# A recommendation kernel on one core: 126 tiles gathered by GpSimd and two fetched by SyncE, where it was 127 and one, and the register loads without range assertions

## Chip, cores and metric

One NeuronCore of one Trainium2 chip runs the whole program. The metric is the device time of one execution in microseconds (us), as a median of several executions.

## What is computed

The model is an attention unit over a behaviour history. `x` has 16,384 rows of 201 ids; the last id is the query, the 200 ahead of it are behaviours. Each id picks a row of 64 floats in the table `emb`.

```python
behaviors = x[:, :-1]
mask = (behaviors > 0).astype(jnp.float32)[..., None]
query = emb[x[:, -1]]
ub = emb[behaviors] * mask
...
feat = jnp.concatenate([q, ub, q - ub, q * ub], axis=-1)
h = dice(feat @ au_W1 + au_b1, au_a1)
h = dice(h @ au_W2 + au_b2, au_a2)
score = h @ au_W3 + au_b3
interest = (ub * score * mask).sum(axis=1)
```

`dice` normalizes over the whole batch of 16,384 rows. A small network on `interest` and `query` gives the output. So each of the 200 positions needs 16,384 table rows of 256 bytes, fetched by id.

## The kernel before

The program goes through the 200 positions one after the other, in a hardware loop of 100 turns with two positions each (`par` 0 and 1). The batch is laid out as 128 partitions by 128 tiles, so one tile is one table row in each of 128 partitions. The rows of a position stand in `rows[:, par]`, one of two buffers.

- **GpSimd** (L275 to L283) gathers tiles 0 to 126 of a position: one indirect DMA per tile (L281), with the 128 row numbers read from `ids_ok`. Ahead of each position it waits for `rows_free` (the buffer has been used up) and `ids_ready`.
- **SyncE** (L236 to L258) fetches the last tile, number `SP_TILE`. It waits for `ids_ready`, issues the load of the ids of two positions later (L241) and a DMA that brings the last tile's 128 ids into one partition, `sp_ids` (L246), then waits for `rows_free` (L249) and for `sp_ids` (L250). Then come 8 groups of 16 rows. A group is one load of 16 ids into 16 registers (L252, a TENSOR_LOAD), two instructions per id that assert its range (FUSED_REGOPS and SEQ_ASSERT, L252 too), and for each row two short register instructions and a DMA of 256 bytes whose source address comes from the register (L257).
- **TensorE** takes a position in 16 chunks of 8 tiles: it transposes the chunk (L293) and projects it (L331, L333). For chunks 0 to 14 it waits for GpSimd's tiles only, for chunk 15 for GpSimd's seven tiles and for SyncE's eight groups.
- **ScalarE and VectorE** copy the transposes, multiply by the query, form the batch statistics, the gates and the weighted sum into `interest`. VectorE clamps the ids (L512) and, behind the last use of a position's rows, raises `rows_free` (L629).

The order on each engine is written out by hand; the engines meet by semaphores. After the last position a network on TensorE and ScalarE ends the program (L385 to L408).

Of the kernel before, what the change touches and what calls it, by code (L numbers as in the profile page):

```python
# [21 lines left out]
I32 = mybir.dt.int32  # L22
# [3 lines left out]
P = 128  # L26
EPS = 1e-9
COLS = 512
CHUNK_TILES = 8
SP_GROUP = 16  # L30
LOOKAHEAD = 2


def din_kernel(nc, ids, emb, au_W1, au_b1, au_a1, au_W2, au_b2, au_a2, au_W3, au_b3,
               mlp_W1, mlp_b1, mlp_W2, mlp_b2, mlp_W3, mlp_b3, identity, same32, same16, out):
    V, D = emb.shape
    B = out.shape[0] * out.shape[1]
    S = ids.shape[0] - 1 - LOOKAHEAD
    TILES = B // P
# [9 lines left out]
    N2 = K2 * COLS  # L49
    WIDE = 2 * COLS  # L50
    RING = 3
    SP_TILE = TILES - 1
    UNBIAS = float(B) / float(B - 1)
    assert 2 * D == P and 4 * H1 == P and 8 * H2 == P and S % 2 == 0

    with ExitStack() as ctx:
        def sb(name, shape, dt=F32):
            return ctx.enter_context(nc.sbuf_tensor(name, shape, dt))
# [4 lines left out]
        def sem(name):  # L63
            return ctx.enter_context(nc.semaphore(name))
# [5 lines left out]
        rows = sb("rows", [P, 2, TILES, D])  # L70
# [9 lines left out]
        prodT = sb("prodT", [P, RING, COLS])  # L80
        ids_raw = sb("ids_raw", [P, 2, TILES], I32)
        ids_ok = sb("ids_ok", [P, 2, TILES], I32)
        sp_ids = sb("sp_ids", [1, 2, P], I32)
        query_ids = sb("query_ids", [P, 2, TILES], I32)
        ident = sb("ident", [P, P])
        same1 = sb("same1", [P, P])
# [62 lines left out]
        gathered = [[sem(f"gathered{p}_{c}") for c in range(CHUNKS)] for p in range(2)]  # L149
        sp_ids_ready = [sem(f"sp_ids_ready{p}") for p in range(2)]  # L150
        sp_begun = sem("sp_begun")
        sp_gathered = [[sem(f"sp_gathered{p}_{g}") for g in range(P // SP_GROUP)] for p in range(2)]
        chunk_turned = sem("chunk_turned")
        chunk_copied = sem("chunk_copied")
        chunk_times_query = sem("chunk_times_query")
# [34 lines left out]
        def column(v):  # L190
            return v.rearrange("(p a) -> p a", a=1)
# [3 lines left out]
        @block.sync  # L195
        def _(sp):
            nonlocal n_consts

            def const(dst, src):
                nonlocal n_consts  # L200
                sp.dma_start(dst, src).then_inc(consts_loaded, 16)
                n_consts += 1


            sp.dma_start(query_ids[:, 0, :], ids[S]).then_inc(query_ids_loaded, 16)
            for s in range(2):
                sp.dma_start(ids_raw[:, s, :], ids[s]).then_inc(ids_loaded[s], 16)
            const(ident[:, :], identity)
            const(same1[:, :], same32)
            const(same2[:, :], same16)  # L210
            with nc.allow_non_contiguous_dma(reason="biases, one value in a partition"):
                for n in range(4):
                    const(b1[n * H1:(n + 1) * H1, :], column(au_b1))
                for n in range(8):
                    const(b2[n * H2:(n + 1) * H2, :], column(au_b2))
                const(b3[:, :], column(au_b3).to_broadcast([P, 1]))
                const(alphas[:, 0:1], column(au_a1).to_broadcast([P, 1]))
                const(alphas[:, 1:2], column(au_a2).to_broadcast([P, 1]))
                for par in range(2):
                    const(m_b1[par * M1:(par + 1) * M1, :], column(mlp_b1))  # L220
                    const(m_b2[par * M2:(par + 1) * M2, :], column(mlp_b2))
                const(m_b3[:, :], column(mlp_b3).to_broadcast([P, 1]))
                sp.wait_ge(cleared, 1)
                for par in range(2):
                    q = slice(par * D, (par + 1) * D)
                    const(wparts[q, :, par * H1:(par + 1) * H1], au_W1.rearrange("(k d) c -> d k c", d=D))
                    const(m_w1i[q, par * M1:(par + 1) * M1], mlp_W1[0:D, :])
                    const(m_w1q[q, par * M1:(par + 1) * M1], mlp_W1[D:2 * D, :])
                    const(m_w2[par * M1:(par + 1) * M1, par * M2:(par + 1) * M2], mlp_W2)
                    const(m_w3[par * M2:(par + 1) * M2, par:par + 1], mlp_W3)  # L230
                for n in range(4):
                    const(w2[n * H1:(n + 1) * H1, n * H2:(n + 1) * H2], au_W2)
                for n in range(8):
                    const(w3[n * H2:(n + 1) * H2, n:n + 1], au_W3)
            sp.wait_ge(table_ready, 32)
            with sp.Fori(0, S // 2) as i:  # L236
                for par in range(2):
                    s = 2 * i + par

                    sp.wait_ge(ids_ready, s + 1)  # L240
                    sp.dma_start(ids_raw[:, par, :], ids[s + LOOKAHEAD]).then_inc(ids_loaded[par], 16)  # L241

                    with nc.allow_non_contiguous_dma(reason="one id in a partition"):
                        sp.dma_start(sp_ids[:, par, :], ids_ok[:, par, SP_TILE:SP_TILE + 1]  # L246
                                     ).then_inc(sp_ids_ready[par], 16)
                    sp.wait_ge(rows_free, s + 1)
                    sp.wait_ge(sp_ids_ready[par], 16 * i + 16)  # L249
                    sp.sem_inc(sp_begun, 1)  # L250
                    for g in range(P // SP_GROUP):
                        _, row_ids = nc.values_load_multi_w_load_instructions(  # L252
                            sp_ids[0:1, par, g * SP_GROUP:(g + 1) * SP_GROUP],
                            engines=[mybir.EngineType.SP], min_val=0, max_val=V - 1)
                        for n, row_id in enumerate(row_ids):
                            lane = g * SP_GROUP + n
                            sp.dma_start(rows[lane:lane + 1, par, SP_TILE, :],  # L257
                                         masked_emb[bass.ds(row_id, 1), :]).then_inc(sp_gathered[par][g], 16)  # L258
            sp.wait_ge(result_ready, 1)
            sp.dma_start(out, result[:, :]).then_inc(stored, 16)  # L260
            sp.wait_ge(stored, 16)
            for par in range(2):
                sp.wait_ge(ids_loaded[par], 16 * (S // 2 + 1))

        @block.gpsimd
        def _(pool):
# [8 lines left out]
            with nc.Fori(0, S // 2, engines=[mybir.EngineType.Pool], hint_back_edge=True) as i:  # L275
                for par in range(2):
                    pool.wait_ge(rows_free, 2 * i + par + 1)  # L277
                    pool.wait_ge(ids_ready, 2 * i + par + 1)
                    pool.sem_inc(gather_begun, 1)  # L279
                    for t in range(SP_TILE):  # L280
                        pool.indirect_dma_start(rows[:, par, t, :], None, masked_emb,  # L281
# [4 lines left out]
        def _(pe):  # L286
# [3 lines left out]
            def turn(src, c):  # L290

                for r in range(PAIRS):
                    last = pe.transpose(turned[:, c % 2, r * P:(r + 1) * P],  # L293
                                        src[:, 2 * r:2 * r + 2, :].rearrange("p t d -> p (t d)"), ident[:, :])
                return last

            def chunk_rows(x, c):
                return x[:, CHUNK_TILES * c:CHUNK_TILES * (c + 1), :]
# [23 lines left out]
            def step(i, par):  # L322
                s = 2 * i + par

                def projection(c):
                    pe.wait_ge(chunk_copied, s * CHUNKS + c + 1)
                    g = c % 2
                    if g == 0 and c >= 4:
                        pe.wait_ge(z1_ready, s * K1 + c // 2 - 1)
                    z = z1_ps[g * D:(g + 1) * D, (c // 2) % 2, :]  # L330
                    pe.matmul(z, w_row[:, :], featT[:, c % RING, :], start=True, stop=False)  # L331
                    pe.wait_ge(chunk_times_query, s * CHUNKS + c + 1)
                    pe.matmul(z, w_prod, prodT[:, c % RING, :], start=False, stop=True  # L333
                              ).then_inc(chunk_projected, 1)

                for c in range(CHUNKS):
                    if c < CHUNKS - 1:
                        pe.wait_ge(gathered[par][c], (i + 1) * (16 * CHUNK_TILES))
                    else:
                        pe.wait_ge(gathered[par][c], (i + 1) * (16 * (CHUNK_TILES - 1)))  # L340
                        for q in sp_gathered[par]:
                            pe.wait_ge(q, (i + 1) * (16 * SP_GROUP))
                    if c >= 2:
                        pe.wait_ge(chunk_times_query, s * CHUNKS + c - 1)
                    turn(chunk_rows(rows[:, par, :, :], c), c).then_inc(chunk_turned, 1)
                    if c >= 1:
                        projection(c - 1)
# [31 lines left out]
            with pe.Fori(0, S // 2) as i:  # L379
                for par in range(2):  # L380
                    step(i, par)
# [280 lines left out]
```

## Time and profile before

| | |
|---|---|
| median of 3 runs | 32002.37 us (32002.34 to 32006.21) |
| the profiled execution: its span, first to last instruction | 32004.1 us |
| the profiled execution: device time beside the span | not recorded apart; the span is used as its time |
| busy: TensorE matmul / VectorE / ScalarE / GpSimd | 47% / 34% / 22% / 75% |
| DMA moved | 895.03 MB, 28 GB/s |

Busy shares count only what an engine executes; register, semaphore and DMA-issuing instructions are not in them, so SyncE has no share at all and its work is read from its queue (SPq). The chain of waits follows the last instruction back to what released it, step by step; its "issue" is time in which an engine waited for nothing that the profile shows. A time from a row of the timeline is counted from the start of the span.

### The profile page before, as it was taken

What the parts mean: (1) busy time and instruction counts of PE and PEld (TensorE: products, weight loads), DVE (VectorE), ACT (ScalarE), POOL (GpSimd) and SP (SyncE); (2) the same over time, 40 slices, a digit from 0 to 9 for tenths busy, and PEclk for the clock granted to TensorE, in tenths of its full rate; (3) what the DMA queues carried; (4) which work ended last, traced back from release to release, by engine and by line L of the source; (5) the groups of instructions that cost most, each with busy time, mean ns of one, the idle gap of its engine ahead of it and who ended that gap; (6) DMA issues with size and microseconds to landing.
All of it is one profiled execution on the core that took longest, in us unless ns stands there. A gap on an engine that the chain in (4) does not pass through costs nothing.

```text
span 32004.1 us, 287638 instructions
## 1 busy us (share of the span) xinstructions
PE 15166.3 (47%) x37184; PEld 6149.5 (19%) x37184; DVE 10834.3 (34%) x18224; ACT 6886.0 (22%) x9166; POOL 24086.4 (75%) x25532
## 2 busy tenths in 40 slices
PE   3444444444444444444444444444444444444445
PEld 1111112111111111111111111111111111111112
DVE  2333333333333333333333333333333333333333
ACT  1222222222222222222222222222222222222222
POOL 7777777777777777777777777777777777777776
PEclk7666666666666666666666666666666666666666
DMA  2111111111111111111111111111111111111111
GB/s 60 27 27 27 27 27 27 27 27 27 27 27 27 27 27 27 27 27 27 27 27 27 27 27 27 27 27 27 27 27 27 27 27 27 27 27 27 27 27 23
DMA packets 931280, 895.03 MB, mean 28 GB/s; under 512 B 494626, under 2 KB 521122, under 8 KB 929570
## 3 DMA queue, kind: packets, MB, share of 16 engines
q0 software_dynamic: 816896, 838.14, 13.9%
q1 hardware_dynamic: 112656, 20.51, 0.3%
q10 hardware_dynamic: 418, 25.60, 0.2%
q14 instruction: 1304, 10.68, 0.1%
q8 instruction: 6, 0.10, 0.0%
HBM read 882.32 MB, written 25.67 MB: 28 GB/s over the span
## 4 chain that ended last, share of the span: by engine, by line
POOL 75%; issue 25%; PE 0%; POOLq 0%; ACT 0%; DVE 0%; DMA 0%; DVEq 0%; ACTq 0%
POOL rows L281 75%; POOL interest L270 0%; PE score_ps L404 0%; PE stat_ps L397 0%; PE z_ps L389 0%; PE z_ps L391 0%; POOLq L275 0%; PE turned L293 0%; POOLq L279 0%; PE score_ps L376 0%; ACT turned L469 0%; PE z_ps L365 0%; POOLq L277 0%; PE z_ps L331 0%; DMA rows<-masked_emb,ids_ok 0%
## 5 line engine op out<-in xcount | busy, mean ns | idle before, releaser
L281 POOL DMA_INDIRECT rows<-masked_emb,ids_ok x25400 | 23965.3, 944 | 7743.0 <-issue 7743.0
L559 DVE TENSOR_TENSOR prodT<-turned,queryT 128x512 f32<-128x512 f32 x3200 | 2192.9, 690 | 16272.1 <-ACT featT L443 16272.1
L293 PE MATMUL turned<-ident,rows 128*128 128x128 f32 x12800 | 3055.4, 387 | 9225.5 <-DMA rows<-masked_emb,ids_ok 9224.3
L443 ACT ACTIVATE featT<-turned 128x512 f32<-128x512 f32 x3200 | 1899.5, 597 | 21778.6 <-PE turned L293 21777.5
L333 PE MATMUL z_ps<-prodT,wparts 128*64 128x512 f32 x6400 | 4494.2, 825 | 3602.0 <-DVE prodT L559 3602.0
L331 PE MATMUL z_ps<-featT,w_row 128*64 128x512 f32 x6400 | 5087.0, 929 | 56.8 <-ACT featT L443 56.8
L293 PEld LDWEIGHTS turned<-ident,rows 128*128 128x128 f32 x12800 | 2060.6, 197 | 12637.1 <-DMA rows<-masked_emb,ids_ok 11021.1
L621 DVE TENSOR_TENSOR z_ps<-rows,score_ps 128x512 f32<-128x512 f32 x3200 | 2207.3, 695 | 1129.1 <-ACT score_ps L480 1032.1
L333 PEld LDWEIGHTS z_ps<-prodT,wparts 128*64 128x64 f32 x6400 | 1205.8, 196 | 6664.9 <-DVE prodT L559 4033.1
L365 PE MATMUL z_ps<-gate,w 128*64 128x512 f32 x3200 | 1602.2, 980 | 1587.8 <-DVE gate L588 1086.4
L612 DVE TENSOR_TENSOR interest<-interest,z_ps 128x512 f32<-128x512 f32 x3200 | 2162.1, 681 | 0.0
L376 PE MATMUL score_ps<-w,hidden 128*128 128x8 f32 x6400 | 1399.2, 362 | 1086.3 <-DVE hidden L588 1086.3
L376 PEld LDWEIGHTS score_ps<-w,hidden 128*128 128x128 f32 x6400 | 1380.3, 332 | 1103.3 <-DVE hidden L588 1103.3
L588 DVE TENSOR_TENSOR gate<-turned,hidden 128x512 f32<-128x512 f32 x1600 | 1106.5, 692 | 1297.1 <-ACT turned L469 1257.5
L546 DVE TENSOR_TENSOR hidden<-z_ps,query_part 128x512 f32<-128x512 f32 x1600 | 1091.2, 682 | 282.5 <-PE z_ps L333 282.5
L469 ACT ACTIVATE turned<-gate,alphas,one_minus 128x512 f32<-128x512 f32 x1600 | 1178.3, 766 | 10.8
L553 DVE BATCH_NORM_STATS2 stats<-hidden 128x6 f32<-128x512 f32 x1600 | 1075.8, 683 | 0.0
L331 PEld LDWEIGHTS z_ps<-featT,w_row 128*64 128x64 f32 x6400 | 825.9, 183 | 988.6 <-issue 765.4
L456 ACT ACTIVATE gate<-hidden,shift,rstd 128x1024 f32<-128x1024 f32 x800 | 964.6, 1229 | 2.6
L365 PEld LDWEIGHTS z_ps<-gate,w 128*64 128x64 f32 x3200 | 370.7, 197 | 2524.3 <-DVE gate L588 1579.3
L588 DVE TENSOR_TENSOR hidden<-turned,hidden 128x512 f32<-128x512 f32 x800 | 553.2, 692 | 845.1 <-ACT turned L469 840.5
L599 DVE BATCH_NORM_STATS2 stats<-hidden 128x6 f32<-128x512 f32 x800 | 534.5, 689 | 423.4 <-ACT hidden L476 423.4
(57 smaller groups left out, 4450.5 us busy)
## 6 DMA issues: line engine op xcount, KB each, us to landing
rows<-masked_emb SPq DMA_DIRECT2D x25600, 0.2 KB
rows<-masked_emb,ids_ok POOLq DMA_INDIRECT x25400, 2.4
masked_emb<-emb ACTq DMA_DIRECT2D x1, 25000.0 KB
ids_raw<-ids SPq DMA_DIRECT2D x202, 64.0 KB, 1.8
sp_ids<-ids_ok SPq DMA_DIRECT2D x200, 0.5 KB
interest<-emb,query_ids POOLq DMA_INDIRECT x128
same<-same SPq DMA_DIRECT2D x2, 64.0 KB
b<-au_b SPq DMA_DIRECT2D x8, 0.1 KB
```

The source lines that it names most:

```text
L281: pool.indirect_dma_start(rows[:, par, t, :], None, masked_emb, bass.IndirectOffsetOnAxis(ids_ok[:, par, t:t + 1], 0)).then_inc(gathered[p ...
L293: last = pe.transpose(turned[:, c % 2, r * P:(r + 1) * P], src[:, 2 * r:2 * r + 2, :].rearrange("p t d -> p (t d)"), ident[:, :])
L331: pe.matmul(z, w_row[:, :], featT[:, c % RING, :], start=True, stop=False)
L333: pe.matmul(z, w_prod, prodT[:, c % RING, :], start=False, stop=True).then_inc(chunk_projected, 1)
L365: mm = pe.matmul(z2_ps[half * D:(half + 1) * D, (k // 2) % 2, :], w2[:, :], gate1[:, k * COLS:(k + 1) * COLS], start=True, stop=True)
L376: mm = pe.matmul(dst, gate2[:, n * P:(n + 1) * P], w3[:, :], start=True, stop=True)
L443: act.activation(featT[:, c % RING, :], turned[:, c % 2, :], ACT.Copy).then_inc(chunk_copied, 1)
L469: act.activation(turned[:, k % 2, :], gate[:, q], ACT.Identity, bias=alphas[:, n:n + 1], scale=one_minus[:, n:n + 1]).then_inc(gate_ready[ ...
L559: dve.tensor_tensor(prodT[:, c % RING, :], turned[:, c % 2, :], queryT[:, c * COLS:(c + 1) * COLS], ALU.mult).then_inc(chunk_times_query, 1)
L588: dve.tensor_tensor(gate[:, q], turned[:, k % 2, :], z[:, q], ALU.mult).then_inc(h_ready[n], 1)
L612: dve.tensor_tensor(interest[:, t, :], interest[:, t, :], z2_ps[:, c % 2, :].rearrange("p (t d) -> p t d", d=D), ALU.add).then_inc(interes ...
L621: dve.tensor_tensor(z2_ps[:, c % 2, :].rearrange("p (t d) -> p t d", d=D), rows[:, par, t, :], score_ps[:, t].rearrange("p (t a) -> p t a" ...
```

## The change

`SP_TILES = 2` makes SyncE fetch tiles 126 and 127 of each position, and GpSimd gather tiles 0 to 125. SyncE has 16 groups of 16 rows instead of 8; a group now covers both tiles of 8 partitions. The register load gets an argument that leaves out the range assertions (VectorE clamps every id in any case). TensorE waits, ahead of chunk 15, for six tiles of GpSimd and for 16 groups of SyncE.

```diff
+SP_TILES = 2
...
-    SP_TILE = TILES - 1
+    SP_TILE = TILES - SP_TILES
+    SP_GROUPS = SP_TILES * P // SP_GROUP
...
-        sp_ids = sb("sp_ids", [1, 2, P], I32)
+        sp_ids = sb("sp_ids", [1, 2, P * SP_TILES], I32)
...
-                        sp.dma_start(sp_ids[:, par, :], ids_ok[:, par, SP_TILE:SP_TILE + 1]
+                        sp.dma_start(sp_ids[:, par, :], ids_ok[:, par, SP_TILE:TILES]
                                      ).then_inc(sp_ids_ready[par], 16)
...
-                    for g in range(P // SP_GROUP):
+                    for g in range(SP_GROUPS):
                         _, row_ids = nc.values_load_multi_w_load_instructions(
                             sp_ids[0:1, par, g * SP_GROUP:(g + 1) * SP_GROUP],
-                            engines=[mybir.EngineType.SP], min_val=0, max_val=V - 1)
+                            engines=[mybir.EngineType.SP], min_val=0, max_val=V - 1,
+                            skip_runtime_bounds_check_because="VectorE clamps every id to the table")
                         for n, row_id in enumerate(row_ids):
-                            lane = g * SP_GROUP + n
-                            sp.dma_start(rows[lane:lane + 1, par, SP_TILE, :],
+                            lane, t = divmod(g * SP_GROUP + n, SP_TILES)
+                            sp.dma_start(rows[lane:lane + 1, par, SP_TILE + t, :],
                                          masked_emb[bass.ds(row_id, 1), :]).then_inc(sp_gathered[par][g], 16)
...
-                        pe.wait_ge(gathered[par][c], (i + 1) * (16 * (CHUNK_TILES - 1)))
+                        pe.wait_ge(gathered[par][c], (i + 1) * (16 * (CHUNK_TILES - SP_TILES)))
```

On SyncE's queue, from the loop's start to the first rows of the first group, before (the register instructions read ISA here; those at L252 are the assertions):

```order
L241 DMA ids_raw<-ids 128x128
L246 DMA sp_ids<-ids_ok 1x128x1
L249 ISA
L252 TENSOR_LOAD sp_ids
L252 ISA x32
L257 ISA
L257 DMA rows<-masked_emb 1x64
```

And the same place of the changed kernel, whose lines are numbered a little higher:

```order
L243 DMA ids_raw<-ids 128x128
L248 DMA sp_ids<-ids_ok 1x128x2
L251 ISA
L254 TENSOR_LOAD sp_ids
L260 ISA
L260 DMA rows<-masked_emb 1x64
```

The 32 assertion instructions of each group are gone, and the fetch of ids brings two per partition.

On GpSimd's queue, the loop over two positions, before:

```order
L275 ISA
L281 DMA rows<-masked_emb,ids_ok 128x64 x127
L277 REGISTER_ALU
L281 DMA rows<-masked_emb,ids_ok 128x64 x127
L275 REGISTER_ALU
```

And of the changed kernel:

```order
L278 ISA
L284 DMA rows<-masked_emb,ids_ok 128x64 x126
L280 REGISTER_ALU
L284 DMA rows<-masked_emb,ids_ok 128x64 x126
L278 REGISTER_ALU
```

One gather of each position has left GpSimd's queue; nothing else stands there.

## Rows read from the trace of the kernel before

**Rows 1.** The page: span, and busy time of each engine.

```profile
span 32004.1 us, 287638 instructions
PE 15166.3 (47%) x37184; PEld 6149.5 (19%) x37184; DVE 10834.3 (34%) x18224; ACT 6886.0 (22%) x9166; POOL 24086.4 (75%) x25532
```

**Rows 2.** The page: the chain that ended last, by engine.

```profile
POOL 75%; issue 25%; PE 0%; POOLq 0%; ACT 0%; DVE 0%; DMA 0%; DVEq 0%; ACTq 0%
```

**Rows 3.** Waits of GpSimd: total us, times, longest us.

```profile
POOL rows L281 <- issue: 7743.0, 25400, 0.3
```

**Rows 4.** The gathers, whole run: ns min/median/max, first and last start.

```profile
L281 POOL DMA_INDIRECT rows<-masked_emb,ids_ok x25400: 940/944/997, 166.1 to 31873.1; - x199
```

**Rows 5.** Timeline of GpSimd: gathers 1 and 43, then gathers 1 and 69.

```profile
15078.80 0.94 POOL L281 DMA_INDIRECT rows<-masked_emb,ids_ok  x1 [0.30 <-issue]
...
15131.22 0.94 POOL L281 DMA_INDIRECT rows<-masked_emb,ids_ok  x1 [0.30 <-issue]
...
15141.20 0.94 POOL L281 DMA_INDIRECT rows<-masked_emb,ids_ok  x1 [0.31 <-issue]
...
15226.11 0.95 POOL L281 DMA_INDIRECT rows<-masked_emb,ids_ok  x1 [0.30 <-issue]
```

**Rows 6.** Timeline of SyncE's queue over one position and the next.

```profile
15077.48 0.50 SPq L246 DMA_DIRECT2D sp_ids<-ids_ok  x1
15137.29 91.12 SPq L257 DMA_DIRECT2D rows<-masked_emb  x128
15236.78 0.36 SPq L241 DMA_DIRECT2D ids_raw<-ids  x1
15237.19 0.52 SPq L246 DMA_DIRECT2D sp_ids<-ids_ok  x1
15296.51 90.86 SPq L257 DMA_DIRECT2D rows<-masked_emb  x128
```

**Rows 7.** SyncE's queue by line, in stretches: loop end, then a position's start.

```profile
L236 SPq COMPARE_BRANCH  x1: 58/58/58, 15228.6 to 15228.6; - x1
L236 SPq FUSED_REGOPS  x1: 56/56/56, 15231.6 to 15231.6; - x1
...
L252 SPq TENSOR_LOAD <-sp_ids x1: 1132/1132/1132, 15131.6 to 15131.6; - x1
```

**Rows 8.** Lines 252 and 257 of SyncE's queue: first row instructions, then the next load and assertions.

```profile
L257 SPq FUSED_REGOPS  x7: 37/37/42, 15137.1 to 15139.7; - x7
...
L252 SPq FUSED_REGOPS  x16: 147/147/157, 15145.0 to 15148.8; - x16
L252 SPq SEQ_ASSERT  x16: 18/18/18, 15145.2 to 15149.0; - x16
L252 SPq TENSOR_LOAD <-sp_ids x1: 1225/1225/1225, 15143.7 to 15143.7; - x1
...
L257 SPq DMA_DIRECT2D rows<-masked_emb x25600: 219/225/353, 110.9 to 31716.7; - x199
```

**Rows 9.** Waits of SyncE: us in total, times, longest us.

```profile
SPq L250 <- DVEq L629: 5226.2, 99, 53.6
SPq L249 <- DVEq L629: 5221.4, 99, 53.6
SPq L241 <- DVE ids_ok L512: 1279.8, 198, 30.2
...
SPq L250 <- DMA sp_ids<-ids_ok: 8.1, 2, 6.5
```

**Rows 10.** VectorE's queue, `rows_free` raised twice, 15000 to 15400 us.

```profile
L629 DVEq EVENT_SEMAPHORE  x2: 21/21/21, 15131.5 to 15290.5; - x2
```

**Rows 11.** Timeline of TensorE: the transpose of chunk 15 of the position fetched above.

```profile
15387.09 1.12 PE L293 MATMUL turned<-ident,rows 128*128 128x128 f32 x4 [4.05 <-DMA rows<-masked_emb,ids_ok]
```

**Rows 12.** The chain in order of time, behind the last gather.

```profile
31873.07 2.45 DMA rows<-masked_emb,ids_ok
```

**Rows 13.** TensorE by stretch near the end: busy (instructions), granted clock, DMA share, GB/s.

```profile
31905.00:31921.00 16.00, 8.58 (x38) 0.50 0.00 0
...
31937.00:31953.00 16.00, 16.00 (x50) 1.00 0.00 0
31953.00:31969.00 16.00, 16.00 (x50) 1.00 0.00 1
...
31985.00:32004.00 19.00, 16.69 (x71) 0.50 0.01 3
```

More of the change, by code:

```diff
@@ L151, in din_kernel @@
         sp_begun = sem("sp_begun")
-        sp_gathered = [[sem(f"sp_gathered{p}_{g}") for g in range(P // SP_GROUP)] for p in range(2)]
+        sp_gathered = [[sem(f"sp_gathered{p}_{g}") for g in range(SP_GROUPS)] for p in range(2)]
         chunk_turned = sem("chunk_turned")
```

## Prediction

> **What bounds the kernel now.** I read the busy shares first. GpSimd leads with 75%, TensorE has 47%, VectorE 34% [rows 1]; the missing quarter of GpSimd must be explained before it can be called the bound. The chain of waits does that: it is GpSimd for 75% and "issue" for 25%, and everything else rounds to zero [rows 2]. The waits of GpSimd say what that issue is: 25,400 gathers with 0.3 us ahead of each, 7743 us in all, and no wait for another engine or a DMA [rows 3]. So GpSimd runs gather behind gather from the first at 166.1 us to the last at 31873.1 us [rows 4]. The pitch, start to start, is (31873.1 - 166.1) / 25,399 = 1.2484 us. It holds over the back edges of the loop too, since they lie inside that mean. A position costs 127 x 1.2484 = 158.5 us. The rest of the program is 166.1 us ahead and 32004.1 - 31873.1 = 131.0 us behind.
>
> SyncE runs beside this. It fetches its tile from 15131.6 us (the first register load [rows 7]) to 15228.4 us (15137.29 + 91.12 [rows 6]), 96.8 us of 158.5. Ahead of that it waits for `rows_free`, up to 53.6 us each time [rows 9]. The rows it fetched by 15228.4 are first asked for at 15387.09 [rows 11], where TensorE had been waiting for GpSimd's DMA. SyncE is early by 159 us.
>
> **The change part by part.**
>
> *One gather fewer per position.* 200 positions, one pitch each: 200 x 1.2484 = 249.7 us off the chain. Which duration to take matters. A gather's own row reads 944 ns [rows 4], and 0.3 us of issue goes with each [rows 3]; both leave with the instruction, so the pitch is the price. By 944 ns alone it would be 188.8 us, and I take that as the small end: it holds if the 0.3 us belonged to something that stays. Nothing in the queue stays in its place.
> The Trainium skill's "Perfetto Trace Analysis" (section "GPSIMD Engine Instruction") says that such a span shouldn't be trusted and that instructions there are timed by the spacing of their starts. By that rule the sum is 249.7 us, by the span 188.8 us; the rows side with the spacing, as 25,399 pitches fill the time between first and last start.
>
> *SyncE's work, doubled in rows.* A group without assertions: the first row's register instruction starts at 15137.1, the next group's load at 15143.7 ends by 15145.0 [rows 8]. That is 7.9 us for 16 rows and one load of 16 ids, about 0.41 us a row and 1.3 us a load. The assertions ran from 15145.0 to 15149.0 and one gap more, 4.1 us a group. Test of the split: 8 x (7.9 + 4.1) = 96.0 us against 96.8 seen. After: 16 x 7.9 = 126.4 us. The edit adds 8 x 7.9 = 63.2 us and removes 8 x 4.1 = 32.8 us, 30 us more in all.
> What hides it is SyncE's own idle time. Follow one position: `rows_free` is raised at 15131.5 [rows 10], the groups end at 15131.6 + 126.4 = 15258.0. Then the back edge, at every second position, 3.0 us [rows 7], and the two DMAs of ids, some 0.9 us (from 15236.78 to the end of the second at 15237.71 [rows 6]). VectorE's ids, which SyncE awaited until 15236.7 before, are ready by then. That makes 15262. The ids then have to land in `sp_ids`; the only visible wait for that was 6.5 us at most [rows 9], before it lay under `rows_free`. So SyncE is ready at 15268.5 at the latest. The next `rows_free` came at 15290.5 [rows 10], and comes 1.25 us sooner now: 15289.2. Twenty us of cover are left. If the cover were gone, SyncE's cycle of about 126.4 + 1.5 (half of the back edge) + 0.9 + 6.5 = 135.3 us would have to beat GpSimd's new 126 x 1.2484 = 157.3 us; it does, by 22 us. Cost: nothing.
>
> *The load of ids for two positions later* (L241) stands behind the groups on SyncE's queue and goes out at about 15261 instead of 15236.8. Its reader, VectorE's clamp, comes a position and a half later; nobody waits.
>
> *`sp_ids` with 256 values.* The issue took 0.50 us for 128 [rows 6]. Bounds: nothing, or another 0.5 us; hidden both ways.
>
> *Eight more semaphore waits on TensorE ahead of chunk 15,* all long met: SyncE's last row is issued at 15258 and asked for near 15386, 128 us later. A semaphore instruction on VectorE's queue takes 21 ns [rows 10], eight of them 0.2 us, under an idle of 4.05 us [rows 11]. Nothing; at the very last position it could show once.
>
> *Chunk 15 has six gathers.* Chunk 15 comes one pitch sooner behind chunk 14, 7.5 us instead of 8.7; TensorE idled 4.05 us there [rows 11], so 2.8 us of idle remain.
>
> *Does more traffic by SyncE slow the gathers?* While SyncE was silent, 42 pitches took 15131.22 - 15078.80, 1.2481 us each. While it issued rows, 68 pitches took 15226.11 - 15141.20, 1.2487 us each [rows 5]. The difference, 0.6 ns, is at the limit of reading. SyncE's active share goes from 61% (96.8 of 158.5) to 80% (126.4 of 157.3), and its issuing is denser, as the assertions are gone: of an active stretch 66% (7.9 of 12.0) was loads and rows, now all is. Row-issuing share doubles from 40% to 80%. Cost: 25,200 x 0.4 x 0.6 to 1 ns, 6 to 10 us at most, and zero at the other end. I take zero and keep 10 us for the range.
>
> *The end.* Behind the last gather come 2.45 us of DMA [rows 12] and then the last position's statistics and the network, 131.0 us. Nothing in it changes. TensorE's granted clock does step there between 0.50 and 1.00 of 2.4 GHz [rows 13], and the new period shifts when: the 32 us at full clock in these rows, if they were granted the lower level, would last up to 32 us longer; the last 19 us at 0.50 could be up to 10 us shorter. I take no shift.
>
> **Sum,** against the profiled execution: 32004.1 - 249.7 = 31754.4 us. That execution lies 1.7 us above the median of the runs, so the median should be 32002.4 - 249.7 = 31752.7 us, 0.78% less.
>
> **The rivals.**
>
> *Nothing is gained, since both engines feed the same transfers.* If DMA were what paces the gathers, moving 128 rows from one issuer to the other would leave the position at 158.5 us and the time at 32002. For it: the gathers follow each other with a constant gap that no row explains. Against it: the chain has DMA at 0% [rows 2], the kernel moves 28 GB/s, and the pitch is 1.248 us whether SyncE adds transfers or not [rows 5].
> The Trainium skill's "DMA: Bandwidth & Descriptors" (section "Issuing engines are not separate DMA queues") has this rule: starting DMAs from several engines saves only the time that a sequencer needs to start them, usually a small part. By the rule's usual case the time would be 32002 us; by its exception, where starting is what costs, 31753. The trace shows the exception.
>
> *SyncE becomes the bound (the slower side).* The place is the wait on `rows_free`; it decides when SyncE's cycle passes 157.3 us, and the kernel is slower than before beyond 158.5. From 135.3 that is 22 us over 256 rows, 0.09 us more per row than the 0.41 of now. The worst case is that the time at the assertions isn't theirs but register work that the next instructions then wait for: 16 x 12.0 + 8.9 = 201 us a position, 200 x 201 + 111 (the first row's DMA starts at 110.9 [rows 8]) + 131 = 40,440 us. For it: one row DMA took 353 ns, half more than the median of 225 [rows 8]. Against it: the median row is what nearly all are, and 147 ns was each assertion's own register instruction.
>
> *The gathers slow by contention, enough to matter.* If the pitch rises by the whole difference between the longest and the median gather, 53 ns [rows 4], at the row-issuing share added, 0.4, the cost is 25,200 x 0.4 x 0.053 = 534 us, and the time 32,290 us. The gain is gone from 1.2484 x 127 / 126 = 1.2583 us, 10 ns more per gather; 0.6 ns was seen [rows 5].
>
> **How the numbers follow.** The forecast, GpSimd's chain shorter by 200 pitches, has 0.93. No gain: 0.03. SyncE as the bound, to any degree: 0.02. Contention beyond the 10 us taken: 0.02, half of that still faster. The range is from the bounds of the forecast's own terms: below, the end at a better clock and a pitch 0.3 ns shorter (8 us), together 31753 - 18 = 31735; above, 32 us of clock and 10 us of contention, 31753 + 42 = 31795. The end by 944 ns a gather, 31814, and the rivals lie outside; the range leaves out no more than 2 in 10. A measurement here tells 0.2%, 64 us, from no change. Faster 0.94, same 0.04, slower 0.02.
>
> **What would show each step.** Right: 25,200 gathers with a pitch of 1.248 us, first start near 166 and last near 31624; the chain again GpSimd and issue; SyncE's 256 rows in some 125 us, its next wait on `rows_free` about 20 to 26 us instead of 53; no assertion left; chunk 15 waiting for GpSimd's DMA. Wrong: a pitch above 1.250 (contention), a chain that runs through SyncE's row DMAs, SyncE not waiting for `rows_free` at all, or an end longer than 131 us.

## The result and the profile after

The changed kernel takes 31754.75 us (31754.44 to 31754.9), against 32002.72 for the kernel before. The ratio is 0.9922, 95% interval 0.9908 to 0.9936: 248 us or 0.78% less. The forecast was 31753.

The page of the changed kernel, with the busy shares and the chain by engine:

```profile
span 31752.8 us, 315438 instructions
PE 15158.0 (48%) x37184; PEld 6131.5 (19%) x37184; DVE 10835.3 (34%) x18224; ACT 6887.0 (22%) x9166; POOL 23897.9 (75%) x25332
...
POOL 75%; issue 25%; PE 0%; POOLq 0%; ACT 0%; DVE 0%; DMA 0%; DVEq 0%; ACTq 0%
```

Nothing in the shape has changed against [rows 1, 2]: GpSimd's gathers and the issue between them are still the whole chain; only their number is smaller. The waits of GpSimd and its gathers over the whole run (ns min/median/max, first and last start):

```profile
POOL rows L284 <- issue: 7683.8, 25200, 0.3
```

```profile
L284 POOL DMA_INDIRECT rows<-masked_emb,ids_ok x25200: 940/944/997, 166.1 to 31625.4; - x199
```

The first gather starts where it did [rows 4], the last 247.7 us sooner. The mean pitch is (31625.4 - 166.1) / 25,199 = 1.24843 us, against 1.24836 before. That difference, 0.08 ns, is 1.9 us over all gathers.

SyncE's queue over one position and the next, and its waits (us in total, times, longest):

```profile
15016.77 126.09 SPq L260 DMA_DIRECT2D rows<-masked_emb  x256
15145.87 0.36 SPq L243 DMA_DIRECT2D ids_raw<-ids  x1
15146.29 0.51 SPq L248 DMA_DIRECT2D sp_ids<-ids_ok  x1
15175.04 126.04 SPq L260 DMA_DIRECT2D rows<-masked_emb  x256
```

```profile
SPq L252 <- DVEq L632: 2704.3, 99, 29.0
SPq L251 <- DVEq L632: 2658.4, 99, 29.0
...
SPq L252 <- DMA sp_ids<-ids_ok: 9.0, 2, 7.6
```

256 rows take 126.1 us where 128 took 91.1 [rows 6]. The wait on `rows_free` is 27.1 us in the mean ((2704.3 + 2658.4) / 198) where it was 52.8 [rows 9]. The wait for VectorE's ids (L241 in [rows 9], 6.5 us a position) is gone: SyncE now comes to it after the ids are ready. So half of its slack is used up and the other half still covers everything. SyncE's row instructions over the run, and its register loads:

```profile
L260 SPq DMA_DIRECT2D rows<-masked_emb x51200: 219/225/360, 105.5 to 31499.7; - x200
```

```profile
L254 SPq TENSOR_LOAD <-sp_ids x3200: 1132/1228/1435, 104.1 to 31491.8; - x189
```

The median row is 225 ns as in [rows 8], although there are twice as many. Line 254 has no assertion instruction left. TensorE at chunk 15:

```profile
15426.73 1.09 PE L296 MATMUL turned<-ident,rows 128*128 128x128 f32 x4 [3.94 <-DMA rows<-masked_emb,ids_ok]
```

It still waits for GpSimd's DMA there, as in [rows 11], and not for SyncE's. The end of the chain, and TensorE's granted clock in three stretches of it (busy, instructions, clock, DMA share, GB/s):

```profile
31625.45 2.39 DMA rows<-masked_emb,ids_ok
```

```profile
31656.00:31672.00 16.00, 8.22 (x38) 0.50 0.00 0
...
31688.00:31704.00 16.00, 16.00 (x50) 1.00 0.00 1
...
31734.00:31752.80 18.80, 16.42 (x70) 0.50 0.01 3
```

The clock steps as in [rows 13]: half of 2.4 GHz, then full, then half again at the very end. From the last gather to the end it is 31752.8 - 31625.4 = 127.4 us, against 131.0.

### The profile page after: what moved, and what is told of

Same layout as the page of the kernel before. It is cut to its first block, busy times and chain, and to the rows that moved or that the text cites. A ratio compares the mean times of both kernels' runs of the same rounds, so it can differ in the third digit from the quotient of the medians.

```text
span 31752.8 us, 315438 instructions
## 1 busy us (share of the span) xinstructions
PE 15158.0 (48%) x37184; PEld 6131.5 (19%) x37184; DVE 10835.3 (34%) x18224; ACT 6887.0 (22%) x9166; POOL 23897.9 (75%) x25332
## 4 chain that ended last, share of the span: by engine, by line
POOL 75%; issue 25%; PE 0%; POOLq 0%; ACT 0%; DVE 0%; DMA 0%; DVEq 0%; ACTq 0%
POOL rows L284 75%; POOL interest L273 0%; PE score_ps L407 0%; PE stat_ps L400 0%; PE z_ps L392 0%; PE z_ps L394 0%; POOLq L278 0%; PE turned L296 0%; POOLq L282 0%; PE score_ps L379 0%; ACT turned L472 0%; PE z_ps L368 0%; POOLq L280 0%; DMA rows<-masked_emb,ids_ok 0%; PE z_ps L334 0%
## 5 line engine op out<-in xcount | busy, mean ns | idle before, releaser
L556 DVE BATCH_NORM_STATS2 stats<-hidden 128x6 f32<-128x512 f32 x1600 | 1075.7, 683 | 0.0
```

## The experiments

### The assertions alone

```diff
-SP_TILES = 2
+SP_TILES = 1
```

> The changed kernel with one tile for SyncE again, so 127 gathers a position; only the range assertions are gone. Theory (GpSimd's 25,400 pitches of 1.248 us set the time, SyncE is cover): 32003 us, as before, with SyncE's stretch shorter, 8 x 7.9 = 63 us instead of 96. Rival (the assertions themselves held something up): some of the 248 us gained appears here, in the extreme all of it, 31755.

Measured: 32005.61 us, ratio 1.000 (0.9991 to 1.001). SyncE's stretch, from the timeline of its queue, shrank from 91 us to:

```profile
15132.61 62.46 SPq L260 DMA_DIRECT2D rows<-masked_emb  x128
```

The time that SyncE no longer spends on assertions it spends waiting for VectorE's ids, 7842.7 us in all where it was 1279.8 [rows 9]; its waits for `rows_free` are as long as before, and so is the whole. Leaving the assertions out is worth nothing by itself. This run also explains the end of the program. Its gathers are those of the kernel before, and the last starts at 31872.8:

```profile
L284 POOL DMA_INDIRECT rows<-masked_emb,ids_ok x25400: 940/944/997, 166.0 to 31872.8; - x199
```

Yet its span is 32000.3 us, an end of 127.5. Its ten runs lie in two bunches, 32001.7 to 32002.4 and 32005.6 to 32005.8. So the end of 131.0 us in the profiled execution of before was one of two ends that the same program shows, some 3.5 us apart, and no property of the kernel.

Where those 3.5 us lie can be read from the two profiled ends, before and changed. Behind the last gather, the statistics of the last chunk (L553, L556) start after 8.59 us (31881.66 - 31873.07) and after 7.34 us (31632.79 - 31625.45). The longest stretch of the network takes 22.00 and 19.80 us. Together that is 3.45 of the 3.6 us. The lines of that stretch, and TensorE's busy time and granted clock in the first 4 us of it and in the last chunk, before:

```profile
31974.29 22.00 PE score_ps L404 x112
```

```profile
31974.30:31978.30 4.00, 4.00 (x29) 0.77 0.02 4
31877.00:31881.00 4.00, 4.00 (x8) 0.52 0.00 0
```

And of the changed kernel:

```profile
31725.22 19.80 PE score_ps L407 x112
```

```profile
31725.20:31729.20 4.00, 4.00 (x38) 1.00 0.02 4
31629.40:31633.40 4.00, 2.75 (x8) 0.83 0.00 0
```

So the two ends differ in when TensorE's granted clock changes between its levels of 1.2 and 2.4 GHz: it rose later in the last chunk and fell sooner in the network. TensorE was busy throughout the 4 us of the network in both executions; what makes the clock fall sooner in one of them isn't shown.

### One gather fewer, with nothing in its place

Tile 126 is never fetched and stays zero: this part of the sum is left out.

```diff
-                    for t in range(SP_TILE):
+                    for t in range(SP_TILE - 1):
...
-                        pe.wait_ge(gathered[par][c], (i + 1) * (16 * (CHUNK_TILES - 1)))
+                        pe.wait_ge(gathered[par][c], (i + 1) * (16 * (CHUNK_TILES - 2)))
...
+            dve.memset(rows[:, :, SP_TILE - 1, :], 0.0)
```

> The kernel before with one gather fewer and nothing in its place: tile 126 is never fetched and stays zero, so this part of the sum is left out. SyncE keeps one tile with assertions. Theory: the same as the changed kernel, 31755 us within 5; then SyncE's second tile costs nothing. Rival (SyncE's doubled rows slow the gathers by some part of the 10 us that the prediction kept): this run is faster than the changed kernel by up to 10 us. Rival (the transfers pace the gathers): also about 31755, with 25,600 row transfers fewer, so this run doesn't tell it apart.

Measured: 31754.6 us (31752.32 to 31756.57), ratio 0.9923 (0.9906 to 0.9939). It is the changed kernel's time, within the scatter of a few us. (Two of its four executions have the longer end; the two with the shorter one, 31752.32 and 31753.01, lie 2.0 us below the four of the changed kernel, which all have the shorter.) The gathers of this run:

```profile
L281 POOL DMA_INDIRECT rows<-masked_emb,ids_ok x25200: 940/944/991, 166.0 to 31623.5; - x199
```

The last one starts 1.9 us sooner than in the changed kernel; both have 127.4 us behind it. So SyncE's second tile costs at most about 2 us of slower gathers, and the 248 us are the gather's alone. This run leaves 25,600 row transfers out, so it can't tell whether transfers or starts are what costs; the changed kernel can, as it moves the same rows as the kernel before.

### The assertions put back on two tiles

```diff
-                            engines=[mybir.EngineType.SP], min_val=0, max_val=V - 1,
-                            skip_runtime_bounds_check_because="VectorE clamps every id to the table")
+                            engines=[mybir.EngineType.SP], min_val=0, max_val=V - 1)
```

> The changed kernel with the assertions put back. Theory: a group is 12.0 us again, 16 of them 192 us, with the two fetches of ids 193 to 201 us a position against 157.3 of GpSimd, so SyncE is the bound: 38,900 to 40,440 us, GpSimd waiting for rows_free. Rival (the assertions cost less than their rows read, or overlap with the issue of rows): under 38,000 us, down to 31755 if they cost nothing.

Measured, one run: 39764.72 us. The waits of SyncE and of GpSimd:

```profile
SPq L252 <- DMA sp_ids<-ids_ok: 313.5, 200, 7.1
```

```profile
POOL rows L283 <- DVEq L631: 7892.0, 194, 43.5
POOL rows L283 <- issue: 7624.5, 25006, 0.5
```

SyncE no longer waits for `rows_free` at all; its only wait left in the loop is the landing of the ids, 1.6 us each time. GpSimd now waits for the buffer, 194 times, 7892 us, and the chain is SyncE's:

```profile
SPq 70%; issue 29%; DMA 1%; PE 0%; ACT 0%; DVE 0%; DVEq 0%; ACTq 0%
```

SyncE's stretch of 256 rows is 187.8 us against 126.1 without assertions:

```profile
20075.04 187.81 SPq L259 DMA_DIRECT2D rows<-masked_emb  x256
```

That is 61.7 us for the 15 groups that lie inside the stretch, 4.1 us a group, as the split of the prediction had it. The leaving out of the assertions, worth nothing above, is here what makes the second tile possible. Each half of the change needs the other: 8,010 us lie between this run and the changed kernel.

### Three tiles

```diff
-SP_TILES = 2
+SP_TILES = 3
```

> The changed kernel with three tiles for SyncE, 125 gathers. Theory: 24 groups of 7.9 us are 190 us, plus 1.5 to 9 us for the loop and the ids, 191 to 199 us a position: 38,500 to 40,000 us, with SyncE as the bound. Rival (SyncE's 0.4 us a row holds only while it has idle time to catch up): more than 40,000. Rival (SyncE isn't tied to anything and the gain goes on): 31505 us, one more 250 us off.

Measured, one run: 39281.31 us. SyncE's rows start at 106.7 and end at 39152.9 us, 195.2 us a position; GpSimd waits for the buffer again:

```profile
L260 SPq DMA_DIRECT2D rows<-masked_emb x76800: 219/225/340, 106.7 to 39152.9; - x200
```

```profile
POOL rows L284 <- DVEq L632: 7663.7, 194, 44.1
```

The row is still 225 ns. SyncE's rate stays what it was; there is just too much of it. 24 groups of 7.97 us (the changed kernel's 127.5 us over 16) are 191.3, and some 4 us of loop and ids give the 195.2.

### Part of a gather moved: 96 rows, then 64

GpSimd gathers the first `LANES` rows of tile 125, SyncE fetches the rest in further groups. The second run has `LANES = 64`.

```diff
+LANES = 96
...
-                        pool.indirect_dma_start(rows[:, par, t, :], None, masked_emb,
-                                                bass.IndirectOffsetOnAxis(ids_ok[:, par, t:t + 1], 0)
+                        n = LANES if t == SP_TILE - 1 else P
+                        pool.indirect_dma_start(rows[0:n, par, t, :], None, masked_emb,
+                                                bass.IndirectOffsetOnAxis(ids_ok[0:n, par, t:t + 1], 0)
...
+                            if g >= SP_MAIN:
+                                lane, t = LANES + (g - SP_MAIN) * SP_GROUP + n, -1
```

> The changed kernel with 96 of 128 rows of tile 125 gathered by GpSimd and the other 32 fetched by SyncE in two more groups; 126 gathers a position still. SyncE then has 18 groups of 7.9 us, 143 us and some 4 us for loop and ids, against 157.3. If a gather's pitch goes by its rows, one gather costs 0.94 us instead of 1.25: 62 us less, 31692. If the pitch is a fixed cost per instruction: 31755, no change. Rival (SyncE is at its limit before the count of groups says so): above 31755.

Measured: 31755.51 us (31751.94 to 31762.77), ratio 0.9922 (0.9905 to 0.9938): no gain over the changed kernel. The gather of 96 rows in the timeline of GpSimd, between full ones:

```profile
15109.53 0.94 POOL L291 DMA_INDIRECT rows<-masked_emb,ids_ok  x1 [0.30 <-issue]
15110.78 0.92 POOL L291 DMA_INDIRECT rows<-masked_emb,ids_ok  x1 [0.30 <-issue]
15112.00 0.95 POOL L291 DMA_INDIRECT rows<-masked_emb,ids_ok  x1 [0.30 <-issue]
15113.26 0.94 POOL L291 DMA_INDIRECT rows<-masked_emb,ids_ok  x1 [0.31 <-issue]
```

It costs 1.22 us instead of 1.25, and the gather behind it 1.26. A quarter of the rows is worth 0.03 us at most; the price is the instruction's. The gathers over the run:

```profile
L291 POOL DMA_INDIRECT rows<-masked_emb,ids_ok x25200: 911/944/998, 166.2 to 31630.5; - x199
```

SyncE had 18 groups here and still waited some 10.6 us for `rows_free`.

> The same with 64 rows gathered and 64 more fetched: SyncE has 20 groups. The three-tile run gave 195.2 us for 24 groups, which is 8.0 us a group and some 4 us besides; 20 groups are 164 us, above GpSimd's 156.7 to 157.3. So SyncE is the bound: 200 x 164 + 107 ahead + 127 behind = 33,030 us within 150. Rival (below some rate SyncE catches up during its waits, and there are no waits): 31630 to 31755, if GpSimd still sets the time.

Measured, one run: 33032.12 us, 2 us from the number expected. With 20 groups SyncE is the bound:

```profile
SPq L256 <- DMA sp_ids<-ids_ok: 263.7, 187, 8.1
```

```profile
POOL rows L291 <- issue: 7631.0, 25023, 0.3
POOL rows L291 <- DVEq L639: 1227.5, 177, 10.8
```

The gather of 64 rows, read at a position where GpSimd didn't wait yet, costs 323.42 - 322.21 = 1.21 us, so half the rows are worth 0.04 us:

```profile
322.21 0.90 POOL L291 DMA_INDIRECT rows<-masked_emb,ids_ok  x1 [0.30 <-issue]
323.42 0.95 POOL L291 DMA_INDIRECT rows<-masked_emb,ids_ok  x1 [0.31 <-issue]
```

So SyncE's limit lies between 18 and 20 groups, where 8.0 us a group plus 4 us says it does: at 157.3 us, 19.2 groups. The changed kernel stands at 16.

### A third tile by ScalarE

ScalarE fetches tile 125 for the next position, a group of 16 rows behind each of its copies of chunks 6 to 13. SyncE brings those ids into one partition too.

```diff
+            def fetch(par, g):
+                _, row_ids = nc.values_load_multi_w_load_instructions(
+                    act_ids[0:1, par, g * SP_GROUP:(g + 1) * SP_GROUP],
+                    engines=[mybir.EngineType.Activation], min_val=0, max_val=V - 1,
+                    skip_runtime_bounds_check_because="VectorE clamps every id to the table")
+                for n, row_id in enumerate(row_ids):
+                    lane = g * SP_GROUP + n
+                    act.dma_start(rows[lane:lane + 1, par, ACT_TILE, :],
+                                  masked_emb[bass.ds(row_id, 1), :]).then_inc(act_gathered[par][g], 16)
...
-                    for t in range(SP_TILE):
+                    for t in range(ACT_TILE):
```

> The changed kernel with a third tile fetched by register address on ScalarE's queue, one group of 16 rows behind each of its copies of chunks 6 to 13, a position ahead; GpSimd gathers 125 tiles. Theory (only the number of gathers sets the time, as long as each issuer has idle time): 31755 - 200 x 1.248 = 31505 us. ScalarE's copy of a chunk may come up to 8 us late, within the 10 us between chunks. Rival (the copies come too late, TensorE and VectorE slide behind the gathers, and rows_free comes after GpSimd wants it): 31,600 and more. Rival (ScalarE and SyncE share what issues DMAs, so SyncE's rows slow down): SyncE's row rises above 225 ns and, beyond 157 us a position, SyncE is the bound again, above 31755.

Measured: 31507.75 us (31506.82 to 31511.52), ratio to the kernel before 0.9845 (0.9829 to 0.9862). It beats both kernels; against the changed one it is 247 us less. The rows of both queues:

```profile
L269 SPq DMA_DIRECT2D rows<-masked_emb x51200: 219/225/353, 107.4 to 31257.9; - x200
...
L459 ACTq DMA_DIRECT2D rows<-masked_emb x25728: 213/213/543, 194.6 to 31373.4; - x200
L296 POOL DMA_INDIRECT rows<-masked_emb,ids_ok x25000: 940/944/984, 166.1 to 31378.9; - x199
```

SyncE's row is 225 ns as ever, and ScalarE's median is 213 ns in this trace both while SyncE issues rows and while it issues none. So the two queues don't slow each other in the median. The pitch of the gathers is (31378.9 - 166.1) / 24,999 = 1.24856 us. ScalarE's copies came late some of the time (2242 us of its idle stood behind its own issue of DMAs) and the chain is still GpSimd's, so it cost nothing.

### A fourth tile, split between both

```diff
+ACT_LANES = 96
...
-                    if ACT_FIRST <= c < ACT_FIRST + ACT_GROUPS:
+                    if c >= ACT_FIRST:
                         fetch(1 - par, c - ACT_FIRST)
+                    elif c < ACT_GROUPS - ACT_AHEAD:
+                        fetch(par, ACT_AHEAD + c)
```

> The third-tile version with a fourth tile off GpSimd: 96 rows of tile 124 by ScalarE (14 groups of 16 rows a position, behind chunks 6 to 15 for the next position and 0 to 3 for its own), 32 by SyncE (18 groups). GpSimd gathers 124 tiles. Theory: 31508 - 249.7 = 31258 us; SyncE needs some 148 of 154.8 us a position (18 groups in 142 us, three fetches of ids, loop and landing), ScalarE 14 x 7.4 + 34 = 138 us. Rival (SyncE or ScalarE has no idle time left and GpSimd waits for rows_free): 31,300 us and more, with a wait of GpSimd on VectorE's semaphore in the profile.

Measured: 31352.8 us (31343.18 to 31357.57), ratio to before 0.9798 (0.9781 to 0.9814). It is the fastest version here, 155 us below the third-tile one, but 95 us above what was expected. The rival's sign is hardly there, as GpSimd waits for the buffer 8 times and 2.4 us in all, but its cause is: the chain has left GpSimd and runs through ScalarE's queue. GpSimd's waits and gathers, the chain, and what ScalarE waited for:

```profile
POOL rows L306 <- DVEq L683: 2.4, 8, 0.3
```

```profile
L306 POOL DMA_INDIRECT rows<-masked_emb,ids_ok x24800: 940/944/992, 166.0 to 31131.4; - x199
```

```profile
ACTq 42%; issue 19%; DVE 15%; PE 12%; ACT 12%; POOL 0%; DVEq 0%; DMA 0%; POOLq 0%
```

```profile
ACT featT L487 <- issue: 16811.8, 2398, 7.4
ACT featT L487 <- PE turned L318: 3875.0, 502, 15.7
```

2398 of its 3200 copies stand behind ScalarE's own issue of rows, and no transpose of the loop waits for a gather's DMA. The profiled execution is the fastest of the four, 31343.18 us, with a span of 31341.3. Its last gather is 6 us later than 24,799 pitches of 1.2484 give. The rest is behind it: 31341.3 - 31131.4 = 209.9 us. ScalarE's first instructions of the last position's statistics (a table load and a square root):

```profile
31221.02 1.28 ACT L503 ACT_TABLE_LOAD   x1 [7.06 <-issue]
31222.32 0.26 ACT L503 ACTIVATE std<-stat_ps,eps 128x1 f32<-128x1 f32 x1
```

And the same square root in the kernel before, whose table load was done long ahead of it:

```profile
31885.12 0.26 ACT L451 ACTIVATE std<-stat_ps,eps 128x1 f32<-128x1 f32 x1 [6.50 <-PE stat_ps L355]
```

In the fourth-tile version it starts 90.9 us behind the last gather (31222.3 - 31131.4), where it was 12.0 (31885.1 - 31873.1). These 78.9 us are the whole difference between 209.9 and the 131.0 of the kernel before. ScalarE isn't late only at the end. The table load of the first position already starts 61.6 us behind that position's last gather (381.2 - 319.6), that of the last one 89.6 us; the lag grows in the last third of the run. From first to last, a position takes ScalarE (31221.0 - 381.2) / 199 = 154.97 us and GpSimd (31131.4 - 319.6) / 199 = 154.83. So ScalarE with what it waits for is as slow as GpSimd, and the two buffers hide its lag until there is no next position. The expectation had 138 us for it; it left out the wait for TensorE's transposes, 3875.0 / 200 = 19.4 us a position, with which its sum is some 157. The longest come at the start of a position, while VectorE is still busy with the weighted sum of the one before and TensorE waits for it. GpSimd's eight waits all come after 28,486 us, when the lag has used up the slack. A fifth tile moved to ScalarE in this way should gain nothing; that wasn't run.

## Why the prediction was right

*The bound, and the price of a gather.* Right. The chain is GpSimd and issue as before, and 200 gathers fewer move the last one by 247.7 us. That the 0.3 us of issue leaves with its instruction (249.7 us, and not 188.8) is shown by the run that only drops the gather: 248 us without any other change to the queues.

*The sum.* From one profiled span to the other it is 251.3 us: 249.7 for the gathers, less 1.9 for the longer pitch, and 3.6 from the end of the program, of which the same kernel shows two lengths. The prediction took no shift of TensorE's clock at the end and kept -10 to +32 us for it; the clock did shift between the two profiled executions, but not by the change. Three of the four runs of the kernel before lie within 1 us of each other with the shorter end, as all four of the changed kernel do, so it drops out of the medians. The working had one loose step: it set the span of 32004.1 against the median of 32002.4. An execution's device time has about 1.9 us beside its span (31754.68 against 31752.8 for the changed kernel), so the profiled execution was the one of 32006.21, with the longer end, 3.8 us above the median and not 1.7. The mistake cancelled, as only the difference was carried over. What the forecast of 31752.7 lacks against 31754.75 is the longer pitch, which it took as zero.

*SyncE's group without assertions.* Predicted 7.9 us and 126.4 for 16. Measured: 126.09 us from the first row's DMA to the last; with the first load some 127.5, or 8.0 a group. The group's 4.1 us of assertions was confirmed by putting them back (61.7 us for 15). That the median row stays at 225 ns at twice the number was confirmed too.

*SyncE's slack.* The wait on `rows_free` was predicted at 20 to 26 us and measured at 27.1. The program waits for `rows_free` first and for the ids behind it (L251, L252), so the landing of the ids isn't ahead of that wait, as the prediction had it, but under it. And it was mis-sized: the prediction took the longest wait it could see, 6.5 us; where it lay bare in every position it was 1.6 (313.5 us over 200). SyncE's idle time a position fell from 52.8 + 6.5 to 27.1 us, 32.1 less. 1.2 of them are the shorter period, and 30.9 are work, where the prediction had 30.

*Contention.* Taken as zero, with 10 us kept for it. Measured: 1.9 us, from the last gather's start in the changed kernel and in the run that only drops the gather. The mean over the whole trace says the same: before, the spacing inside a position was 1.24846 us where SyncE issued rows beside the gather and 1.24828 where it didn't. So the 0.6 ns that the prediction read from one stretch of each kind was 0.18 ns; at 10,000 more gathers with rows beside them (20,188 against 10,145) that is 1.8 us. Whether it grows with a busier SyncE isn't shown. The run with 18 groups has a pitch of (31630.5 - 166.2) / 25,199 = 1.24863 us, but it is one execution on another chip, the slowest of its four by 7 us, and there the spacing was longer without rows beside it too (1.24846).

*The rivals.* "Nothing is gained" fell with the result: the same rows are moved, and 248 us are gone. The Trainium skill's rule that starting DMAs from several engines saves only the starting ("DMA: Bandwidth & Descriptors", section "Issuing engines are not separate DMA queues") holds here literally: the starting is all there is to save, since it takes all the time, 1.248 us a gather. The trace agrees with the rule's wording and not with its usual case, in which the starting is small beside the DMA: the last gather's DMA landed after 2.39 us. SyncE as the bound didn't happen, but the runs with assertions, with 20 groups and with three tiles show that mechanism complete, with the wait of GpSimd on `rows_free` as its sign. The arithmetic of the prediction's worst case, 40,440 us, is that of the run with assertions put back, which came out at 39,765, mostly because the worst case held that same 6.5 us.

What remains open: why TensorE's granted clock changes sooner in some executions than in others, which gives the end of the program its two lengths.

## What to carry to other kernels

When one engine is nothing but a row of equal instructions, its time is their number times the spacing of their starts. Any instruction that another queue can take is worth that spacing, up to the point where the helper's own cycle passes the new period. Work out that point from the helper's queue before choosing a size: here 16 groups are free, 18 are free, 20 cost 1,277 us. Trimming an engine that waits gains nothing by itself, and may be just what lets it take the next piece.

A helper that lags inside the slack of two buffers hardly shows in the waits of the engine ahead of it. It shows in the chain, and it is paid for at the end. When sizing a helper's share, count what it waits for on other engines beside its own work.

## What the runs showed of the hardware

- An indirect gather is paid by the instruction: 128 rows of 256 bytes 1.248 us, 96 rows 1.22 us, 64 rows 1.21 us (start to start).
- A register load of 16 ids took 1.23 us on SyncE, the DMA of one row 0.225 us there and 0.213 us on ScalarE, and issuing on both queues at once left the median of either unchanged.
- Rows issued by SyncE beside a gather made its spacing 0.18 ns longer, of 1.248 us.
- The two assertion instructions of an id took 0.26 us (4.1 us over 16), against some 0.41 us for the whole fetch of its row.
